# Order of a low-rank factor's split, and two gathers held back, in an adapted four-layer kernel

## What was changed

ScalarE and VectorE split factor `a0` ahead of weight unit 2 instead of behind it. GpSimd sends the gather of `b0` once unit 0 is split, and that of the gate/up factor `agu` once unit 2 is split; before, both went out right behind that of `a0`.

```diff
             gather(G_A0, a0_raw[:], a0)
+            pool.wait_ge(split_done, split_count(0))
             gather(G_B0, b_raw[0:GRP], b0)
+            pool.wait_ge(split_done, split_count(2))
             gather(G_AGU, agu_raw[:], agu)
             pool.wait_ge(split_done, split_count(4))
@@ ScalarE
             for n in range(len(W_PARTS)):
+                if W_PARTS[n][0] == 2:
+                    a0_hi()
                 first_hi(n)
                 if n == 0:
                     first_x_hi(0)
                 if n + 1 < len(X_PARTS):
                     first_x_hi(n + 1)
-                if W_PARTS[n][0] == 2:
-                    a0_hi()
             b0_hi()
@@ VectorE
             for n in range(len(W_PARTS)):
+                if W_PARTS[n][0] == 2:
+                    a0_lo()
                 first_lo(n)
...
-                if W_PARTS[n][0] == 2:
-                    a0_lo()
```

## The computation

```python
x = x + (x @ W + b + (x @ A0[id]) @ B0[id] * 2.0)                # layer 0, 1024 x 1024
g = x @ Wg.T + 0.5 * lora(Ag, Bg);  u = x @ Wu.T + 0.5 * lora(Au, Bu)
h = silu(g) * u                                                  # 256 x 2752
x = x + (h @ Wd.T + 0.5 * lora(Ad, Bd))                          # layer 1
x = x + (x @ B2[id].T) @ A2[id].T                                # layer 2, rank 16
x = x + (x @ B3[id].T) @ A3[id].T                                # layer 3, rank 16
```

## Baseline

| what | value |
|---|---|
| time, median of 3 runs | 246.89 us (245.5 to 248.18) |
| profiled execution: its time / span of the slowest core | 246.18 us / 244.4 us |
| spans of the 8 cores | 241.2 to 244.4 us |
| TensorE busy | 233.9 us (96%) |
| VectorE busy | 160.0 us (65%) |
| ScalarE busy | 130.0 us (53%) |
| DMA over the span | 44.43 MB, 182 GB/s |
| first layer, 9 to 16 / 16 to 18.5 / 18.5 to 20.5 / 20.5 to 28.3 us: TensorE busy | 6.25 / 1.71 / 0.03 / 7.80 us |
| the same stretches: DMA share | 1.03 / 0.99 / 0.96 / 0.90 |

### One profiled run, no edit

The page is one execution under the profiler, slowest core; times in us unless marked ns, Lnnn a source line. Parts: engine busy times, 40 slices in busy tenths (PEclk is TensorE's granted clock), DMA queues, the critical chain, the costliest instruction groups (busy, mean ns, idle before and its releaser), DMA issues.

```text
span 244.4 us, 3577 instructions; the slowest of 8 cores (241.2 to 244.4 us)
## 1 busy us (share of the span) xinstructions
PE 233.9 (96%) x1400; PEld 207.3 (85%) x1400; DVE 160.0 (65%) x250; ACT 130.0 (53%) x215; POOL 18.9 (8%) x35
## 2 busy tenths in 40 slices
PE   7976999999999999999999999999999999999991
PEld 7955889888888888888888888888988888888980
DVE  1446699779966687657888657866856565565222
ACT  3435564478755567545777547755744443333011
POOL 8500110004300100000300000000000000000000
PEclk9999999999999999999999999999999999999997
DMA  5999767346997475453597553444485554700005
GB/s 88 273 256 305 242 191 210 152 173 194 260 301 279 168 240 188 170 196 91 188 264 261 186 186 117 173 174 172 176 274 174 172 172 178 233 22 0 3 0 172
DMA packets 8624, 44.43 MB, mean 182 GB/s; under 512 B 1088, under 2 KB 1744, under 8 KB 4384
## 3 DMA queue, kind: packets, MB, share of 16 engines
q1 hardware_dynamic: 7344, 40.11, 49.5%
q0 software_dynamic: 1120, 3.84, 6.5%
q10 hardware_dynamic: 144, 0.26, 0.4%
HBM read 43.16 MB, written 1.05 MB: 181 GB/s over the span
## 4 chain that ended last, share of the span: by engine, by line
PE 80%; DVE 9%; DMA 5%; SPq 2%; ACT 2%; issue 1%; ACTq 0%
PE acc L800 75%; DMA raw<-in_weights 5%; PE proj L800 4%; DVE wlo L562 4%; SPq L271 1%; DVE res L660 1%; DVE res L664 1%; DVE x_both L562 1%; ACT whi L357 1%; SPq L267 1%; ACT res L552 0%; ACT rows_hi L357 0%; DVE r_gu L654 0%; DVE r_uv L654 0%; DVE r_up L654 0%
## 5 line engine op out<-in xcount | busy, mean ns | idle before, releaser
L800 PE MATMUL acc<-x_both,whi 128*128 128x512 f32 (+1 forms) x400 | 136.4, 384 | 1.5 <-DVE x_both L562 0.7
L562 DVE TENSOR_TENSOR wlo<-raw,whi 128x1024 fp32r<-128x1024 f32 (+2 forms) x76 | 88.7, 1167 | 32.9 <-ACT whi L357 32.8
L800 PE MATMUL acc<-x_both,wlo 128*128 128x256 f32 x384 | 107.5, 280 | 0.0
L357 ACT ACTIVATE whi<-raw 128x1024 fp32r<-128x1024 f32 (+2 forms) x76 | 76.4, 1007 | 20.9 <-PE acc L800 13.4
L800 PEld LDWEIGHTS acc<-x_both,whi 128*128 128x128 f32 x400 | 73.9, 188 | 15.5 <-DVE wlo L562 1.0
L800 PEld LDWEIGHTS acc<-x_both,wlo 128*128 128x128 f32 x384 | 72.5, 189 | 1.3
L800 PE MATMUL acc<-act_both,whi 128*128 128x512 f32 (+1 forms) x189 | 59.6, 370 | 0.0
L800 PE MATMUL acc<-act_both,wlo 128*128 128x256 f32 x168 | 47.0, 280 | 0.0
L800 PEld LDWEIGHTS acc<-act_both,whi 128*128 128x128 f32 x189 | 34.1, 188 | 5.8
L800 PEld LDWEIGHTS acc<-act_both,wlo 128*128 128x128 f32 x168 | 31.7, 189 | 0.1
L357 ACT ACTIVATE x_both<-res 128x256 fp32r<-128x256 f32 (+2 forms) x20 | 9.2, 460 | 37.4 <-DVE res L677 16.7
(11 more groups left out here) (124 smaller groups left out, 162.5 us busy)
## 6 DMA issues: line engine op xcount, KB each, us to landing
raw<-in_weights SPq DMA_DIRECT2D x33, 1024.0 KB, 6.4
raw<-in_weights SPq DMA_DIRECT2D x4, 512.0 KB, 11.1
out_y<-res SPq DMA_DIRECT2D x3, 256.0 KB, 3.1
raw<-in_weights SPq DMA_DIRECT2D x4, 128.0 KB, 5.0
res<-in_x SPq DMA_DIRECT2D x2, 256.0 KB, 5.9
raw<-in_weights SPq DMA_DIRECT2D x2, 256.0 KB
raw<-in_last_weights SPq DMA_DIRECT2D x1, 512.0 KB, 3.6
res<-in_x SPq DMA_DIRECT2D x1, 384.0 KB
```

Of the source, the lines that this page charges most:

```text
L357: return nc.scalar.activation(dst, src, ACT.Copy, scale=scale)
L562: return nc.vector.tensor_tensor(dst, src, hi.bitcast(F32), ALU.subtract)
L800: return pe.matmul(dst, stationary, moving, start=start, stop=stop)
```

## Forecast, written ahead of the run

The prediction took TensorE, hardly idle from 51 us, as the bound, with VectorE pacing the first layer's chain into it. It took 1.2 us saved there from 246.9, giving 245.7 us, range 244.0 to 247.6.

## Measured

Run time went up by 9.7%.

The kernel takes 270.92 us (269.92 to 271.61), where the kernel before, timed beside it, takes 246.09 us (245.50 to 248.18): a ratio of 1.097, 95% interval 1.093 to 1.102. The change costs 24.8 us.

The account below looks back on a forecast made before the run.

Parts of the forecast that it names:

- the change counts only for what it takes out before 51 us: From 51 us TensorE hardly idles, so only time taken out earlier, in the first layer, counts: 1.2 us off 246.9.
- a late `b0` would again be 10.2 us under way and land at 24.0: First layer: `b0`'s gather, sent near 13.8, lands 2.7 us after ScalarE's present take-up; first sum 1.0 us late, time 247.9.
- two gathers held back make a gather sooner: The held gathers stop sharing the transfers' engines with weights; if the gather for `a0` lands sooner, TensorE saves 2.0 us.
- the early split of `a0` saves 1.2 us: First layer: TensorE's 2.03 us wait for `a0` shrinks; the projection ends at 21.4 instead of 22.6, saving 1.2 us.
- a stall costs only its own length: Taken for granted in the sums: the late `b0` case shifts the first sum 1.0 us, to 247.9, with no clock term.

## Review

### Why the prediction was wrong

The forecast was 245.7 us; the kernel took 270.92. The main cause of the measured time: the held gather of `b0` left TensorE idle for 2.4 to 5.5 us in the first layer; its granted clock fell to half, came back to full and then went to 0.81 of full for some 160 us, and that costs some 21 us of the 24.8. With the same late `b0`, but 36 filler matmuls in the hole, the clock stayed at 1.00 and the kernel took 249.53 us, against 245.76 us for the kernel before beside it. With `b0` in time, but TensorE made to idle at the same place, it took 270.01. Why the clock goes on from full to 0.81 is open.

- **That the change counts only for what it takes out before 51 us.** This is the step that failed. It took the work behind the first layer as fixed, since TensorE hardly idles there. But the length of that work hangs on the granted clock: a pair of matmuls (a product with the high part of a weight unit, then one with its low part) takes 0.35 us at 1.00 and 0.40 at 0.81. The sum had no term for a clock that a stall brings down, and that term measured some 21 us.
- **That a late `b0` would again be 10.2 us under way and land at 24.0.** This stood in the prediction as the strongest way to a slower kernel, with 247.9 us. The delay happened as described, and the landing was mis-sized: sent at 14.16 on the slowest core, `b0` took 12.6 us and was rounded at 26.81, and VectorE's first sum started at 32.19 instead of the 29.3 given for this case. From the rounding to that sum it is 5.4 us, as the prediction had it (5.3). With the filler, and so without any fall of the clock, the late gather costs 3.8 us, against the 1.0 given. The prediction gave 0.06 to a time over 1% longer, which was far too little: all eight cores took `b0` up later than any core had before (23.3 to 26.8 us, before 20.2 to 22.0).
- **That two gathers held back make a gather sooner.** That held for `a0` and the weights, and not for `b0` itself. On core 6, from 14 to 17 us, the gathers had 48.8% of the transfer engines' time before, and 3.6% after; unit 3 could be rounded at 18.12 instead of 20.38. But `b0`'s packets then came among the weights that had gone ahead: from 21 to 24 us the gathers' queue, with `b0` and `agu` in it, had 19.7% of that time and the weights' 78.9%, and `b0` was rounded at 26.17 instead of 21.34. The Trainium skill, "DMA: Bandwidth & Descriptors", section "SWDGE vs HWDGE vs iDMA", says that each transfer engine round-robins between queues which the software-made and the hardware-made descriptors feed separately; the shares of the two queues here agree that both run side by side.
- **That the early split of `a0` saves 1.2 us.** The wait of the projection for the factor is gone on every core, as predicted. What that saves was over-sized. With the early split alone, and no gather held, the kernel took 245.41 us against 245.76, 0.35 us less; the interval of the ratio, 0.994 to 1.000, reaches to no gain at all. The wait of 2.03 us was read on one core; on the other seven it was 0 to 1.6 us. And on that one core TensorE's waits for the low parts of weight units, up to 60 us, grew from 0.7 to 2.7 us in its stead: behind the factor stood the landing of the weights, for which ScalarE waited 3.40 us ahead of unit 3.
- **That a stall costs only its own length.** The sums took this for granted. On the slowest core the granted clock stood at 0.50 (1.2 GHz) at the end of the stall and went to 1.00 (2.4 GHz) once TensorE worked again; then it went to 0.81. Of the first two the Trainium skill, "TensorE: Matmul & The Clock Gate", Part 1, "The HAM clock gate", says the same: an idle array is gated to 1.2 GHz and a busy one has 2.4. The trace agrees. Of the third, the same Part of the Trainium skill, in its warning on a peak-current limiter, gives a level of 13/16, which is 0.8125, for a whole die while the load lasts, once three of its cores run dense matmuls. The level agrees with the trace. The occasion does not: the kernel before runs its matmuls on all eight cores at 1.00 from 51 to 200 us. Nor does the extent: here the 0.81 came by pairs of cores. The two lower levels differ much in price: with `b0` alone held, two of five executions took 250.72 and 250.97 us, and in the one of them that was profiled the clock fell to half on seven cores and to 0.81 on none; the other three took 269.76 to 270.86.

### What to carry to other kernels

Before holding back a transfer, follow what waits for it on every engine, and price its flight at the moment of the new issue, when the queues are full, not by what it took before. On a kernel bound by TensorE, a stall of some microseconds is not priced by its length alone: here it brought the clock down for some 160 us. So keep TensorE at work through a wait that can't be avoided, as the 36 filler matmuls did here, for a gain of some 21 us. A wait read on one core is that core's; look at the same wait on all of them before it goes into a sum.

### What the runs showed of the hardware that was not expected

In the changed kernel the full clock came back first after the half clock, and only 3 to 8 us later, with TensorE busy, the clock went to 0.81 (core 0: 1.00 from 37 to 41 us, 0.81 from 42). It returned to 1.00 on all eight cores between 200 and 203 us, with TensorE still busy. The gate and up products of the second layer had ended on these cores at about 195 to 198 us, and only down products were left of that layer; whether that change of work brought the clock back is not shown.

The 0.81 came by neighbouring pairs of cores, not by dies: with TensorE paused by hand, cores 2 to 5 had it (267.1 to 268.0 us) and cores 0, 1, 6 and 7 did not (245.5 to 248.6 us, mean clock 0.983 to 0.989), though one die is cores 0 to 3. Nor did it come each time: with `b0` alone held, two executions of five stayed near 251 us and three were at 270. And a low clock came without a held gather too, in one of 13 executions of the kernel before (264.23 us, 0.873 on cores 0 and 1) and in one of 11 of the kernel with `a0` split early and no gather held (273.75 us, 0.816 to 0.824 on cores 0 to 3); without traces of these, whether TensorE stalled there stays open. What decides whether a pair of cores goes from the half clock to full and stays there, or goes on to 0.81, stays open.
